# GpSimd's waits placed elsewhere in a graph network kernel, with a fourth gather buffer in the softmax layers

### What does this kernel compute?

```python
def _genconv(x, src, dst, W1, b1, g, be, W2, b2):      # three times
    msg = jax.nn.relu(x[src]) + EPS_MSG
    out = _softmax_aggregate(msg, dst, n) + x
    h = out @ W1 + b1
    ...  # batch norm over the nodes, relu
    return h @ W2 + b2

def _layer(x, ea, src, dst, nw, ew, fnw, fnb, few, feb):  # three times
    h = jax.nn.relu(x @ nw.T)
    e = jax.nn.relu(ea @ ew.T)
    e2 = jnp.concatenate([h[src] + h[dst], e], axis=-1)
    agg = jax.ops.segment_sum(e, dst, num_segments=x.shape[0])
    n2 = jax.nn.relu(jnp.concatenate([agg, h], axis=-1) @ fnw.T + fnb)
    e2 = jax.nn.relu(e2 @ few.T + feb)
    return (n2, e2)
```

### What does the change do?

The softmax layers use a fourth gather buffer and three banks and three tiles for the sums. GpSimd still waits for a free buffer, now one pair further back, and has further waits on the units of the dense product, one in 32/3 gathers. PE's turn of a pair's sums and VectorE's adding come one step later, the one-hot is made two pairs ahead, and its comparison values are read from `iota_w` where they were read from PSUM. The scatters wait for PE once in six, where it was once in four, on a count that is three pairs closer, and six early ones wait for transposed columns. In the edge layers a gather waited for PE each time (four gathers, four waits on a group); now three of sixteen do, on work closer behind.

```diff
-def slot_of(i):
-    return (i if i < WHOLE else i - WHOLE - 1) % SLOTS3
+def slot_of(i, whole):
+    return i % SLOTS if whole == 0 else i % SLOTS3 if i < whole else (3, 2, 0, 1)[(i - whole) % SLOTS]
...
 def free_after(i, whole):
-    return max(0, i - SLOTS3 + 1 if i != whole + 1 else i - 1)
+    if whole == 0:
+        return max(0, i - SLOTS + 1)
+    return max(0, i - SLOTS3 + 1) if i < whole else (0, 3, whole, whole)[i - whole] if i < whole + SLOTS else i - SLOTS + 1
+
+def units_by(step):
+    last = [r * BLOCKS + min(BLOCKS, UNIT * (u + 1)) - 1 for r in range(len(REGIONS)) for u in range(UNITS)]
+    return sum((n - 2) / STEP_BLOCKS <= step for n in last)
...
+        pair_parts = [flat_ring[:, b * PARTS3:(b + 1) * PARTS3] for b in range(SLOTS3)] + [second[:, PARTS3:2 * PARTS3]]
...
         def scatters(e, S):
...
-                if i % EACH == 0:
-                    reached(e, S("few_e0"), 2 * pairs_behind(n))
+                if i in turned_by:
+                    e.wait_ge(S("xT"), turned_by[i])
+                if i % 6 == 0:
+                    reached(e, S("few_e0"), 2 * pairs_behind(i))
...
-        def pairs_behind(n):
-            return min(NPAIR, max(0, 9 * n // 8 - 17))
+        turned_by = {28: 4, 32: 5, 36: 7, 40: 9, 44: 11, 48: 13}
+        def pairs_behind(i):
+            return min(NPAIR, max(0, 9 * i // 32 - 14))
...
-            late = 2
+            late = 3
...
-            columns = ps[7][:, 0:WW]
-            by_node = [work[0:WW, b, 0:2 * D] for b in range(2)]
+            columns = iota_w[:, :]
+            by_node = [work[0:WW, 0, 0:2 * D], work[0:WW, 1, 0:2 * D], work[0:WW, 0, 2 * D:4 * D]]
+            SUM_BANKS = [0, 1, 7]
...
+            def behind_sums(i):
+                return {PAIRS: [PAIRS - 3, PAIRS - 2], PAIRS + 1: [PAIRS - 1], PAIRS + 2: []}.get(i, [i - late])
...
             def pool(e, S):
+                stands = [int(RUN * k) for k in range(9, int(8 * PAIRS / RUN))]
                 for i in range(PAIRS):
                     reached(e, S("sums"), free_after(i, whole))
...
-                    pair_gathers(e, S, i, whole)
+                    if 8 * i < stands[0]:
+                        reached(e, S("sums"), i - 2)
+                    for t in range(2 * J):
+                        if 8 * i + t in stands:
+                            e.wait_ge(S("dense"), units_by((8 * i + t) / 8 - 1.7))
+                        pair_gather(e, S, i, t, whole)
...
-                    paces = [("turn2", RING), ("ew2", RING + 2), ("turn1", RING - 3), ("turn2", RING - 1)]
-                    for j, (name, lag) in enumerate(paces):
-                        wait(e, S(name), i - lag)
+                    paces = {0: {0: ("turn2", 5)}, 1: {1: ("ew2", 7)}, 2: {3: ("turn1", 2)}, 3: {}}[i.off % 4]
+                    for j in range(J):
+                        if j in paces:
+                            name, lag = paces[j]
+                            wait(e, S(name), i - lag)
```

More of the change, by code:

```diff
@@ L52 @@
 SLOTS3 = 3
+RUN = 32 / 3
 GROUP0 = 106
@@ L75, in step_of, with pairs_in @@
     return max(0, int((n - 3) / STEP_BLOCKS))
-def slot_of(i):
-    return (i if i < WHOLE else i - WHOLE - 1) % SLOTS3
+def slot_of(i, whole):
+    return i % SLOTS if whole == 0 else i % SLOTS3 if i < whole else (3, 2, 0, 1)[(i - whole) % SLOTS]
+def pairs_in(slot, layer, n=PAIRS):
+    whole = WHOLE if layer else 0
+    return sum(slot_of(k, whole) == slot for k in range(n))
 def landed(layer, i):
-    slot = slot_of(i)
-    return layer * sum(slot_of(k) == slot for k in range(PAIRS)) + sum(slot_of(k) == slot for k in range(i + 1))
+    slot = slot_of(i, WHOLE if layer else 0)
+    return sum(pairs_in(slot, k) for k in range(layer)) + pairs_in(slot, layer, i + 1)
 def free_after(i, whole):
-    return max(0, i - SLOTS3 + 1 if i != whole + 1 else i - 1)
+    if whole == 0:
[4 more added lines that the diff above has]
+    return sum((n - 2) / STEP_BLOCKS <= step for n in last)
 def dense_jobs():
-    jobs = [(pairs_of(c) + 3, c * CH, pairs_of(c), True) for c in range(CUT // CH)]
+    jobs = [(pairs_of(c) + 4, c * CH, pairs_of(c), True) for c in range(CUT // CH)]
     chunks = 0
@@ L482, in gnn_kernel @@
         PARTS3 = 2 * J * 3 * D
-        pair_parts = [flat_ring[:, b * PARTS3:(b + 1) * PARTS3].bitcast(BF16).rearrange("p (t x) -> p t x", x=6 * D) for b in range(SLOTS3)]
+        pair_parts = [flat_ring[:, b * PARTS3:(b + 1) * PARTS3] for b in range(SLOTS3)] + [second[:, PARTS3:2 * PARTS3]]
+        pair_parts = [t.bitcast(BF16).rearrange("p (t x) -> p t x", x=6 * D) for t in pair_parts]
         def pair_onehot(e, i, columns, to_hot=hot):
@@ L593, in attributes_sync, with pair_gather @@
                 e.wait_ge(S(f"term_out{b}"), 16 * (NPAIR // 2))
[L595 to L603, removed]
+        def pair_gather(e, S, i, t, whole):
+            b = slot_of(i, whole)
+            h, j = divmod(t, J)
+            to, table = (pair_rows[:, b, t, 0:D], msg_table) if i < whole else (pair_parts[b][:, t, :], split_table)
+            e.indirect_dma_start(out=to, out_offset=None, in_=table,
+                                 in_offset=bass.IndirectOffsetOnAxis(ap=src_idx[:, 2 * i + h, j:j + 1], axis=0)
+                                 ).then_inc(S(f"gather_rows{2 * b + h}"), 16)
         def scatters(e, S):
@@ L1211, in gathered @@
             s = i.off % RING
-            wait(e, S(f"gather_rows{s}"), i, 8, 64 - 8 * s + 64 * L * sum(slot_of(k) == s // 2 for k in range(PAIRS)))
+            wait(e, S(f"gather_rows{s}"), i, 8, 64 - 8 * s + 64 * sum(pairs_in(s // 2, k) for k in range(L)))
         def first_indices(e, S):
@@ L1296, in tail_bank, with bank_of @@
                 return tail_banks[n - len(JOBS)]
+            def bank_of(k):
+                return ps[SUM_BANKS[k % 3]]
             def turned(k):
-                return ps[k % 2][:, 2 * D:2 * D + 2 * WW].rearrange("p (k w) -> p k w", k=2)
+                return bank_of(k)[:, 2 * D:2 * D + 2 * WW].rearrange("p (k w) -> p k w", k=2)
+            def behind_sums(i):
+                return {PAIRS: [PAIRS - 3, PAIRS - 2], PAIRS + 1: [PAIRS - 1], PAIRS + 2: []}.get(i, [i - late])
             def rows_landed(e, S, k):
@@ L1305, in half_landed @@
             def half_landed(e, S, k, h):
-                e.wait_ge(S(f"gather_rows{2 * slot_of(k) + h}"), 64 * landed(layer, k))
+                e.wait_ge(S(f"gather_rows{2 * slot_of(k, whole) + h}"), 64 * landed(layer, k))
             def sync(e, S):
@@ L1417, in act @@
                         rows_landed(e, S, i)
-                        e.activation(pair_rows[:, slot_of(i), :, D:2 * D], pair_rows[:, slot_of(i), :, 0:D], ACT.Exp, bias=negc[:, :]
+                        e.activation(pair_rows[:, slot_of(i, whole), :, D:2 * D], pair_rows[:, slot_of(i, whole), :, 0:D], ACT.Exp, bias=negc[:, :]
                                      ).then_inc(S("exp"), 1)
@@ L1429, in act @@
                         e.wait_ge(S("sums"), k + 1)
-                        reached(e, S("turned"), k - whole - 1)
-                        e.activation(by_node[k % 2], ps[k % 2][0:WW, 0:2 * D], ACT.Copy).then_inc(S("by_node"), 1)
+                        reached(e, S("turned"), k - whole - 2)
+                        e.activation(by_node[k % 3], bank_of(k)[0:WW, 0:2 * D], ACT.Copy).then_inc(S("by_node"), 1)
                     for n, node, least, sparse in jobs_of(i - 1):
@@ L1492, in pe @@
                 for i in range(PAIRS + 3):
[L1493 to L1498, removed]
+                    for k in behind_sums(i):
+                        if whole <= k < PAIRS:
+                            e.wait_ge(S("by_node"), k - whole + 1)
+                            for kind in range(2):
+                                ins = e.transpose(turned(k)[:, kind, :], by_node[k % 3][:, kind * D:(kind + 1) * D], ident[0:WW, 0:WW])
+                            ins.then_inc(S("turned"), 1)
                     if i == PAIRS:
@@ L1503, in pe @@
                     if 0 <= k < PAIRS:
-                        b = slot_of(k)
-                        reached(e, S("acc"), k - 1)
+                        b = slot_of(k, whole)
+                        reached(e, S("acc"), k - 2)
                         e.wait_ge(S("onehot"), k + 1)
@@ L1517, in pe @@
                                 for q in range(3):
-                                    ins = e.matmul(ps[k % 2][0:WW, 0:2 * D], hot_b[k % SLOTS][:, t, :],
+                                    ins = e.matmul(bank_of(k)[0:WW, 0:2 * D], hot_b[k % SLOTS][:, t, :],
                                                    pair_parts[b][:, t, q * 2 * D:(q + 1) * 2 * D], start=(t == q == 0),
@@ L1540, in dve @@
                     e.memset(t[:, 1, :], 0.0).then_inc(S("zero"), 1)
-                e.tensor_copy(columns, iota_w[:, :]).then_inc(S("zero"), 1)
                 def times_rows(u):
@@ L1572, in dve @@
                         unit(u)
-                e.wait_ge(S("zero"), 2 * SLOTS + 1)
```

(11 more changed lines are left out.)

### Where does the old version spend its time?

How to read it: one execution, slowest core, us unless ns; L and a number is a source line. 1 busy time by engine, 2 the same in 40 slices (tenths; PEclk the granted TensorE clock), 3 DMA queues, 4 the chain that set the end, 5 groups by cost and what they waited for, 6 DMA issues and landing times.

```text
span 3704.7 us, 73465 instructions
## 1 busy us (share of the span) xinstructions
PE 3348.6 (90%) x22631; PEld 2290.6 (62%) x22631; DVE 1908.6 (52%) x4048; ACT 1214.0 (33%) x2569; POOL 2652.8 (72%) x2750
## 2 busy tenths in 40 slices
PE   2899994999998899999799999986899999999997
PEld 0566662656666565666556566675677777777775
DVE  7675551232325713232652323284777777777776
ACT  1442220000003500000430000074666666656665
POOL 3777776777775677777467777748777777777774
PEclk6899997999999999999899999998999999999998
DMA  7686554777774777777477777746666666656663
GB/s 286 205 262 195 185 181 156 247 232 238 246 246 137 272 243 245 243 244 243 121 271 234 254 235 253 232 134 182 157 163 161 160 164 162 165 154 163 159 162 81
DMA packets 367697, 747.53 MB, mean 202 GB/s; under 512 B 102785, under 2 KB 197659, under 8 KB 366722
## 3 DMA queue, kind: packets, MB, share of 16 engines
q0 software_dynamic: 134912, 331.04, 31.7%
q1 hardware_dynamic: 224679, 362.01, 30.5%
q10 hardware_dynamic: 7899, 51.90, 3.6%
HBM read 613.65 MB, written 131.02 MB: 201 GB/s over the span
## 4 chain that ended last, share of the span: by engine, by line
PE 70%; DMA 9%; POOL 8%; DVE 5%; issue 5%; ACT 1%; ACTq 1%; DVEq 0%; POOLq 0%; SPq 0%
PE ps L1486 30%; PE ps L1518 10%; POOL ring L2122 7%; DMA ring<-h_table,idx_ring 6%; PE ps L2132 4%; PE ps L661 4%; PE ps L649 3%; PE ps L667 3%; PE ps L2151 3%; PE ps L653 2%; PE ps L2163 2%; PE ps L2134 2%; PE ps L2169 2%; PE ps L1531 1%; PE ps L1837 1%
## 5 line engine op out<-in xcount | busy, mean ns | idle before, releaser
L601 POOL DMA_INDIRECT ring<-split_table,src_idx x1240 | 1183.5, 954 | 410.8 <-issue 372.0
L1486 PE MATMUL ps<-spare,acc 128*128 128x500 fp8e4 x5292 | 1157.2, 377 | 95.5 <-DMA spare<-adjacency 64.2
L2122 POOL DMA_INDIRECT ring<-h_table,idx_ring x832 | 860.8, 1035 | 255.3 <-issue 202.7
L1486 PEld LDWEIGHTS ps<-spare,acc 128*128 128x128 bf16 x5292 | 519.2, 98 | 673.4 <-DMA spare<-adjacency 69.0
L1587 DVE TENSOR_TENSOR onehot<-onehot,ps 128x168 f32<-128x168 f32 x165 | 54.1, 328 | 1026.8 <-PE ps L1497 1005.6
L614 POOL DMA_INDIRECT adjacency<-acc x408 | 411.8, 1009 | 177.4 <-issue 122.5
L1431 ACT ACTIVATE work<-ps 84x256 f32<-84x256 f32 x155 | 58.9, 380 | 1439.3 <-PE ps L1518 1439.3
L1518 PE MATMUL ps<-ring,onehot 128*84 128x256 bf16 x3720 | 432.5, 273 | 2.0 <-DMA ring<-split_table,src_idx 2.0
L1518 PEld LDWEIGHTS ps<-ring,onehot 128*84 128x84 bf16 x3720 | 402.3, 118 | 3.8 <-DMA ring<-split_table,src_idx 2.8
L2132 PE MATMUL ps<-ident,ring 128*128 128x128 f32 x1664 | 258.8, 278 | 116.1 <-DMA ring<-h_table,idx_ring 77.6
L2132 PEld LDWEIGHTS ps<-ident,ring 128*128 128x128 f32 x1664 | 187.5, 142 | 151.8 <-issue 58.6
(11 more groups left out here) (329 smaller groups left out, 4650.0 us busy)
## 6 DMA issues: line engine op xcount, KB each, us to landing
acc<-split_table SPq DMA_DIRECT2D x104, 768.0 KB, 4.8
spare<-adjacency SPq DMA_DIRECT2D x108, 512.0 KB, 6.5
e_few<-spare SPq DMA_DIRECT2D x104, 512.0 KB
acc<-e_few SPq DMA_DIRECT2D x208, 256.0 KB
work<-in_edge_attr SPq DMA_DIRECT2D x104, 256.0 KB
spare<-rel_rows SPq DMA_DIRECT2D x208, 126.0 KB
split_table<-acc ACTq DMA_DIRECT2D x32, 768.0 KB, 3.4
ring<-split_table,src_idx POOLq DMA_INDIRECT x1240
```

The costliest lines, as they stand in the source:

```text
L601: e.indirect_dma_start(out=to, out_offset=None, in_=table, in_offset=bass.IndirectOffsetOnAxis(ap=src_idx[:, 2 * i + h, j:j + 1], axis=0)) ...
L1486: ins = e.matmul(ps[2 + 2 * c + kind][:, 0:width], split[j % 2][:, k, q, kind * D:(kind + 1) * D], moving, start=(b == q == 0), stop=(b == ...
L2122: e.indirect_dma_start(out=rows[:, s, j, :], out_offset=None, in_=h_table, in_offset=bass.IndirectOffsetOnAxis(ap=idx_ring[:, s, j:j + 1], ...
```

### What were the times without the change?

| | before |
|---|---|
| time, median of 3 | 3691.97 us (3688.47 to 3700.96) |
| the profiled execution's own time | 3706.54 us |
| its span | 3704.7 us |
| mean granted TensorE clock | 0.961 |
| PE busy | 3348.6 us, 90% |
| GpSimd (POOL) busy | 2652.8 us, 72% |
| VectorE (DVE) busy | 1908.6 us, 52% |
| ScalarE (ACT) busy | 1214.0 us, 33% |
| last scatter starts | 593.2 us |
| softmax layers' gathers start | 601.3 to 2417.5 us |
| edge layers' gathers start | 2546.8 to 3659.9 us |

### What did the forecast say?

PE and GpSimd were taken to bind the softmax layers almost equally, GpSimd the edge layers, scatters the first part. The sum was 3692 - 8 - 3 = 3681 us, range 3645 to 3715, with 0.47 for faster by over 0.3%.

### Did it help?

The kernel needs nearly the same time, 0.37% more.

The kernel after takes 3708.21 us (3703.5 to 3711.26) against 3693.84 us (3687.05 to 3703.48) before, 13 runs each. The ratio is 1.0037, 95% interval 1.0028 to 1.0046: slower by 14 us.

What follows compares the result with a forecast made beforehand.

Steps and rivals of the forecast that it cites:

- No spacing of waits helps there: Softmax layers, mid-layer: PE at 10.4 us and eight gathers at 10.1 us bind almost equally, so spacing waits gains nothing.
- 8 us from the fourth buffer: Softmax layers: of GpSimd's 22 us waiting for a buffer, 8 us gained, with PE idle at second and third layer starts.
- 3 us from the third bank and the later adding: Softmax layers: taking the last pairs in one step and a third bank for sums gain 1 us a layer, 3 us.
- 0 for the edge layers: Edge layers follow GpSimd at 1.34 us a gather; old waits already pass and new ones should too, so 0 gain.
- The rival that was named: Edge layers: closer waits really stop GpSimd, 208 groups lose 0.15 us each, 31 us, giving 3712 us; slower overall had 0.22.
- 0 for the scatters: First part, bound by scatters: their 959 ns and 0.30 us remain, and the tighter pace behind PE should pass, 0.
- Contention that stays: Edge layers: the gathers' excess over 952 ns, in a 1038 ns gather, looks like contention that stays; counted as 0.

### Why was the prediction wrong?

The main cause of the 14 us is a line beside the waits: VectorE makes the one-hot matrix of a pair by comparing each edge's target (`rel`) with a row of column numbers, and the change reads these numbers from SBUF (`iota_w`), since their PSUM bank went to a third set of sums. With that alone in the kernel before, the time rose by 0.59% (0.42 to 0.75%), 22 us. With the fourth buffer alone the time was 1.0006 of that before, and with the fourth buffer and the numbers read from SBUF it was 1.0031, 9 us more; the whole change costs 14 us, 1.0037. The measured time does lie within the range of 3645 to 3715 us, but not for the reason that its upper side was drawn from: that was a loss in the edge layers, which did not come.

- **The operand's move, not costed at all.** The prediction was 3681 us, 11 us faster, and its sum had no term for VectorE's operand. This is the step that failed. A gather of GpSimd that starts while the one-hot runs is held up by it: 1.27 and 1.33 us in place of 0.95 us, each ending 0.82 us after the one-hot. Over a layer's mid-part the gathers' mean went from 954 to 975 ns; 440 gathers in a layer make that 9 us. The one-hot itself was no slower for its operand (795 ns both ways, with nothing else changed; 850 ns in the whole change, where its place in VectorE's order is another). The Trainium skill states the rule: its page "SBUF — State Buffer", section "SBUF: two separate sides", has GpSimd and VectorE share a pair of ports under an exclusive lock, which a VectorE instruction with two SBUF inputs also takes against a GpSimd instruction that reads SBUF. By that rule `rel` and `iota_w` in SBUF lock and `rel` with PSUM does not, and the trace agrees: 0.95 us beside the one in PSUM. In one thing it differs: by that section whichever of the two starts first keeps the pair for its whole instruction, but in the kernel before with that one change a one-hot that started at 2299.67 us, inside a gather of 2299.51 to 2300.46 us, took its usual 0.80 us, so it was not held. That it is this port and nothing else inside the chip is the page's statement; the runs show what the operand's place changes, and the lengthened gathers.
- **"No spacing of waits helps there", since both engines are near their limit.** No run speaks against it, and it should have warned: GpSimd's eight gathers take 10.1 us against PE's 10.4 us and more in a step, so 0.17 us on a pair (8 x 21 ns) uses up slack in one layer and shows in another. The first layer has the slack while there are three buffers: with the numbers read from SBUF in that layer alone the time was 1.0002 (0.999 to 1.0014) of that before. The second and third layer end on GpSimd's last gathers: PE's waits for them rose from 0.9 to 8.0 us and from 0.9 to 7.8 us, 14 us in all. That is the size of the loss, not an account of all of it: in the profiles the time from the first layer's first gather to the second's, too, went from 616.6 to 620.3 us, where PE waits for no gather, and that stays open.
- **8 us from the fourth buffer.** Mis-sized: alone, with its waits, it measured +0.06% (-0.06 to +0.18%), so a gain of at most 2 us. GpSimd's waits behind the pairs' sums did fall, from 21.8 to 9.6 us (7.4 us new ones behind the dense product came in), but PE had work meanwhile. At the start of the second layer PE stood idle 17 us before and 17 us after the whole change, for it waits there for VectorE's splitting of the rows (15.3 and 15.2 us). Where the gathers were lengthened, the buffer seems to be worth more: with the numbers in SBUF the loss was 0.59% without it and 0.31% with it, two intervals that just overlap.
- **3 us from the third bank and the later adding.** Not seen: with and without them the rest of the softmax part costs the same, 0.32 and 0.31%, but each within 0.12 or 0.13%, 4 to 5 us, so that 3 us are not excluded.
- **0 for the edge layers, since the waits pass.** Right in mechanism: 0.305 us before a gather with four waits on a group and with the new spacing. The new spacing alone gave 0.9996 (0.9984 to 1.0008). The rival that was named, GpSimd stopped there at a cost of 31 us, did not come.
- **0 for the scatters.** In the trace they hold: 959 ns median, last start 593.2 us before and 592.3 us after. No run changed their waits alone; the whole change (1.0037) and its softmax part alone (1.0032) differ by less than their intervals.
- **"Contention that stays".** The prediction read the edge gathers' excess over 952 ns (mean 1038 ns) as contention with another engine and did not ask with what, nor whether the change adds such contention in the softmax layers. There the excess was 2 ns, and it became 23. The trace of before had the answer: an edge gather that starts at 2702.40 us, 0.05 us after a VectorE `tensor_tensor` with both inputs in SBUF, takes 1.48 us, and one of the softmax layers beside such an instruction 1.42 us.

### What carries over to other kernels?

When a change moves an operand from PSUM to SBUF to free a bank, cost it on the neighbours, not only on the instruction that reads it: here VectorE's own time stayed at 795 ns and GpSimd's indirect DMAs paid about 0.3 us at most meetings. Where two engines are within a few per cent of each other, ask which of them a stage ends on: the same longer gathers cost nothing that can be measured in a layer where GpSimd had been waiting for PE, and showed as waits of PE in the two layers that end on the gathers. And waits that always pass were free here (0.30 us before a gather with or without one; 0.9996 with the edge layers' waits thinned out), so thinning them out gave nothing back.

### What did the runs show of the hardware?

- An indirect DMA on GpSimd (0.95 us) that starts while a VectorE `tensor_tensor` with both inputs in SBUF runs is lengthened. In the kernel before with nothing but the one-hot's values moved to SBUF, such gathers ended 0.81 to 0.85 us after the one-hot when they were lengthened (77 of 106 took over 1.05 us, the longest 1.56 us); those that started in the last 0.13 us of it were not. Nine gathers that had started 0.005 to 0.042 us before the one-hot were caught as well and took 1.61 to 1.65 us; those that had started 0.10 us or more before it took 0.95 to 0.99 us, but for one (1.21 us) between the first one-hots of a layer. With one input of the one-hot in PSUM the 202 gathers that meet it take 0.95 to 1.03 us.
- Short waits at a layer's end can cost more than themselves: after idle times of 3.64 and 2.46 us twelve matmuls took 2.79 us in place of 1.48 us, with a granted clock of 0.57 and 0.78 in the 4 us around them; after one of 2.43 us, 5 us earlier, they still took 1.48 us. In the kernel with the one-hot's values in SBUF alone PE's waits on gathers rose by 14 us and the time by 22 us; the clock explains 2.6 us of the difference in the third layer, and the rest stays open.
